# Fetching one or two of every 64 gathered tiles by single rows on SyncE and ScalarE, in a five-pass graph-network kernel

## The chip, the cores and the metric

The program runs on one core of a Trainium2 chip. The metric is the device time of one execution in microseconds (us), lower being better. Three runs of the kernel before gave 11008.3, 11008.9 and 11011.33 us, a median of 11008.9 us. The profile is of one further execution of the same program.

## The reference, cut to what matters

The kernel computes a chain of four graph layers on 12500 nodes with 64 features and 212500 directed edges. Five times the features of each edge's source node are summed at its destination node:

```python
def _sage_conv(x, src, dst, W_l, b_l, W_r):            # twice: 64 -> 128 -> 128 features
    agg = segment_sum(x[src], dst)
    deg = segment_sum(ones, dst)
    return agg / maximum(deg, 1) @ W_l + b_l + x @ W_r
h = relu(layernorm(x)); x = x + sage(h)                # relu(conv0), relu(conv1), then @ W_out
h = relu(layernorm(x)); x = x + sheaf(h)               # msg = Fve^T Fue h[src] * norm, summed by dst
h = relu(layernorm(x)); x = x + linear(h)              # cat(h[dst], h[src]-h[dst]) @ W.T + b, mean by dst
h = relu(layernorm(x)); x = x + gin(h)                 # msg = relu(h[src] + edge_attr @ We.T + be)
```

So there are five edge passes, which the kernel names SAGE0, SAGE1, SHEAF, LINEAR and GIN. Each has the same pattern: gather one row of a node table per edge, and add the rows by destination.

## The kernel before, in words

The edges are sorted by destination. They are padded to 208 groups of 8 tiles of 128 edges (1664 tiles), and 8 groups make an octet, so a pass has 26 octets of 64 tiles. The nodes are cut into 25 chunks of 512.

**The edge work.** For each tile GpSimd starts one indirect DMA (`gather`, called at line 807), which brings the 128 source rows of the tile from the pass's table in HBM (`tab_h0`, `tab_h1`, `tab_sheaf`, `tab_h3`, `tab_h4`; the profile prints most of them as `tab_h`) into one slot of a ring of four groups (`ringS` twice, `srcI`, `dstI`). The row numbers lie in `ixS`, of which SyncE reloads one half every four groups (`refill`, line 704). Before it gathers a group GpSimd waits with `held` (line 358, a helper for waits) until TensorE has summed the group four places back, whose slot it writes. VectorE builds 8 one-hot matrices per group (line 1517 is its helper for every operation), TensorE multiplies the 8 tiles with them and adds them up in PSUM (`tile_sums`; line 1157 is its helper `mm`; `group_sums` has the waits in front), and VectorE adds the result to `acc`. In GIN the rows first meet an edge term: VectorE adds, ScalarE takes relu into `msg`, and TensorE sums `msg`.

**The node work.** The work on node chunk j is spread as pieces over octet 3+j of the same pass. On ScalarE these are `stage` (two copies into `stH` and `stA`, line 858), `std` (line 911), `relu_rows` (line 931) and `put` (a copy of a transposed block). On SyncE they are stores of a chunk (`store_h1`, `store_xr` and so on, line 572). The next pass starts when the last chunk of its table is stored. Loops run over octets in hardware (`Fori`); octets 0 to 2 have no node piece, and two more chunks come after the last octet.

**Order.** Each engine runs its own program in written order, and meets the others at semaphores only. `summed[h]` counts sums of even (h=0) and odd (h=1) groups, `landed[r]` counts gathers landed in slot r. Nothing reorders the work.

**Start.** SyncE loads weights, stores the sorted edge numbers as `tab_src`, loads both halves of `ixS`, and then runs `spread_rows`, which writes the block-diagonal weights `w2bd` and `webd` and the table `tab_rel`. GpSimd waits for the stores of `tab_h0` and starts with SAGE0.

Of the kernel before, what the change touches and what calls it, by code (L numbers as in the profile page):

```python
# [26 lines left out]
SAGE0, SAGE1, SHEAF, LINEAR, GIN = range(5)  # L27

# [34 lines left out]
def gnn_kernel(nc, x, src, dst, edge_attr_16, W_l0, W_r0, b_l0, W_l1, W_r1, b_l1, W_out, b_out,  # L63
# [19 lines left out]
    with ctx:  # L83
# [21 lines left out]
        tab_rel = nc.dram_tensor("tab_rel", (NRT * P, P), BF16, kind="Internal").ap()  # L105
        tab_src = nc.dram_tensor("tab_src", (P, (NG + 4) * UT), I32, kind="Internal").ap()
# [87 lines left out]
        negp = sb("negp", [P, 1])  # L194
        onesB = sb("onesB", [1, P], BF16)
# [104 lines left out]
        attr_in = pair("attr_in")  # L300
        onehot_ready, summed, added, msg_ready = pair("onehot_ready"), pair("summed"), pair("added"), pair("msg_ready")
# [132 lines left out]
        class Group:  # L434
# [25 lines left out]

            def landed(self, k):
                return self.scaled(16 * UT * 2, 16 * UT * (self.c // 4 + 1 + NQUAD * k))
# [39 lines left out]
        def _(sp):  # L502
# [189 lines left out]
            def sorted_():  # L692
                B = fast

                def refill(k, e):

                    half_ = 1 if e.s == 0 else 0
                    column = e.scaled(OCT * UT, (e.c + 4) * UT)  # L700
                    done = e.scaled(16 * UT * 2, 16 * UT * ((e.c + 4) // OCT + e.c // OCT + NQUAD * k))
                    for r in range(4):
                        held(sp, sp_turns, (landed[r], done))
                    sp.dma_start(ixS[half_][:, :], tab_src[:, bass.ds(column, 4 * UT)])\
                        .then_inc(index_ready[half_], 16)
# [18 lines left out]

                def edges(k, each, early, late):
# [3 lines left out]
                    def octet(u, c0, j, first=False, last=False):  # L729
                        for s in range(OCT):  # L730
                            e = Group(u, c0 + s)
                            if each:
                                each(e, not last)
                            if s == 0:
                                if not first:
                                    refill(k, e)
                                if j is not None and early:
                                    early(j, B)
                            if s == 4:
                                refill(k, e)  # L740
                                if j is not None and late:
                                    late(j, B)
# [16 lines left out]
                for k in range(2):  # L759
                    sp.dma_start(ixS[k][:, :], tab_src[:, k * 4 * UT:(k + 1) * 4 * UT]).then_inc(index_ready[k], 16)  # L760
                spread_rows()
                edges(SAGE0, None, store_h1, None)
# [17 lines left out]
                sp.wait_ge(index_ready[0], 16 * (1 + NOCT * (GIN + 1)))  # L780

# [4 lines left out]
        def _(pool):  # L786
# [44 lines left out]
            def sorted_():  # L831
                def octet(k, tab, width, u, c0, first=False):
                    for s in range(OCT):
# [7 lines left out]
                        for t in range(UT):  # L841
# [14 lines left out]
        def _(act):  # L856
# [193 lines left out]
            def sorted_():  # L1050
# [8 lines left out]
                def rows1(j):  # L1059
                    stage(1, j, C + 1, C, octet_sums(SAGE0, j))  # L1060
                    keep_h1(j, B)

                nodes(rows1)
# [66 lines left out]
                nodes(rows4)  # L1130
# [24 lines left out]
        def _(pe):  # L1155
# [166 lines left out]
            def tile_sums(h, lhs, M, place=None):  # L1322
                place = sums[h] if place is None else place
                for u in range(UT):
                    last = mm(place[0:M, :], lhs[:, u, 0:M], onehot[h][:, u, :], start=(u == 0), stop=(u == UT - 1))
# [186 lines left out]
        def _(dve):  # L1512
# [585 lines left out]
            def sorted_():  # L2098
# [4 lines left out]
                for t in ring[2:]:  # L2103
                    v.memset(t[:, :, C:C + 1], 1.0)
                def window_start(e):
# [99 lines left out]
                def with_edges(e):  # L2205
# [3 lines left out]
                    tt(relu_in, ring[e.r][:, :, 0:C], edgeP.rearrange("p (t f) -> p t f", f=C), ALU.add)\  # L2209
                        .then_inc(pre_relu, 1)  # L2210
# [30 lines left out]
```

## Time and profile before

| What | Value |
|---|---|
| Median of three runs | 11008.9 us |
| The profiled execution: its own time | 11012.68 us |
| The profiled execution: its span | 11010.9 us, on core 0 |
| Mean granted TensorE clock over the span | 0.662 of full speed |
| GpSimd (POOL) busy | 7875.0 us, 72% |
| TensorE busy, weight loads | 6041.8 us, 55%; 5069.3 us, 46% |
| VectorE busy | 4546.7 us, 41% |
| ScalarE busy | 2102.2 us, 19% |
| DMA | 38 GB/s over the span, queues up to 15.2% busy |

A row of the profile names the line, the engine, the operation, the tile written and the tiles read. A row with several numbers divided by strokes has minimum, median and maximum. A queue name such as SPq stands for the engine that starts the transfers. A number in square brackets is the idle time ahead of the instruction, with what released it.

### The profile page before, as it was taken

The numbers are of one execution on the slowest core, as the hardware profiler recorded it, in microseconds if no ns is written. First come the engines' busy times: TensorE is split into PE (matmuls) and PEld (weight loads), VectorE is DVE, ScalarE is ACT, GpSimd is POOL, SyncE is SP. The second block draws the span as 40 slices with busy tenths as digits, with TensorE's granted clock in tenths as the row PEclk, the third lists the DMA queues.
The fourth block names the chain that finished last, engine by engine and source line by source line (L and its number), as shares of the span: only waits on it lengthen the run. The fifth ranks groups of instructions, "written<-read, shape, count | busy, mean of one in ns | idle before, by whom it ended". The sixth has DMA issues, their size and how long they took to land.

```text
span 11010.9 us, 126775 instructions
## 1 busy us (share of the span) xinstructions
PE 6041.8 (55%) x33212; PEld 5069.3 (46%) x33212; DVE 4546.7 (41%) x11012; ACT 2102.2 (19%) x5704; POOL 7875.0 (72%) x8331
## 2 busy tenths in 40 slices
PE   3555555535555555777777774344444455555556
PEld 3444444434444444666666664333333333333334
DVE  5444444413333333888888884122222222222222
ACT  1000000000000001666666662000000001111111
POOL 4777777677777775766666665777777767777775
PEclk7666666656666666887878876566565666666665
DMA  4111111122222221211111111111111111111111
GB/s 54 30 30 31 29 30 30 28 52 59 57 58 58 58 59 42 43 42 41 41 41 41 41 41 28 28 29 28 29 28 28 29 30 33 33 33 33 33 33 37
DMA packets 573210, 420.63 MB, mean 38 GB/s; under 512 B 399785, under 2 KB 439533, under 8 KB 572989
## 3 DMA queue, kind: packets, MB, share of 16 engines
q0 software_dynamic: 266240, 354.95, 15.2%
q1 hardware_dynamic: 293741, 60.29, 2.8%
q10 hardware_dynamic: 13008, 3.28, 0.2%
q14 instruction: 185, 1.52, 0.0%
q8 instruction: 36, 0.59, 0.0%
HBM read 386.36 MB, written 31.53 MB: 38 GB/s over the span
## 4 chain that ended last, share of the span: by engine, by line
POOL 56%; issue 25%; DVE 9%; PE 6%; ACT 3%; DVEq 1%; DMA 0%; POOLq 0%; SPq 0%; ACTq 0%
POOL ringS L807 28%; POOL dstI L807 14%; POOL srcI L807 13%; PE psA L1157 4%; ACT onehot L1094 1%; DVE prod L1517 1%; DVE psB L1517 1%; PE psD L1157 1%; DVE vecs L1517 1%; DVEq L2106 1%; DVE vecA L1517 1%; PE psB L1157 1%; DVE psB L1695 1%; DVE rest L1517 1%; DVE sc L1661 0%
## 5 line engine op out<-in xcount | busy, mean ns | idle before, releaser
L807 POOL DMA_INDIRECT ringS<-tab_h,ixS x3328 | 3142.9, 944 | 1239.1 <-issue 1019.7
L1157 PE MATMUL psA<-onehot,msg 128*64 128x128 f32 x6656 | 1432.6, 405 | 1148.7 <-DVE onehot L1517 825.9
L1517 DVE TENSOR_TENSOR acc<-acc,psA 64x128 f32 (+2 forms) x1040 | 293.7, 282 | 4247.3 <-PE psA L1157 4131.4
L1157 PE MATMUL psA<-onehot,ringS 128*65 128x128 f32 (+2 forms) x4992 | 1118.7, 417 | 1652.7 <-DMA ringS<-tab_h,ixS 945.2
L1157 PEld LDWEIGHTS psA<-onehot,msg 128*64 128x64 f32 x6656 | 1293.1, 217 | 1401.3 <-issue 1399.4
L807 POOL DMA_INDIRECT dstI<-tab_h,ixS x1664 | 1574.0, 946 | 507.1 <-issue 506.8
L807 POOL DMA_INDIRECT srcI<-tab_h,ixS x1664 | 1574.0, 946 | 507.1 <-issue 506.8
L1157 PEld LDWEIGHTS psA<-onehot,ringS 128*65 128x65 f32 (+2 forms) x4992 | 1028.7, 259 | 1720.5 <-issue 1720.1
L1517 DVE TENSOR_TENSOR onehot<-psD,rel 128x1024 f32<-128x1024 f32 x832 | 1015.5, 1221 | 251.4 <-issue 251.3
L807 POOL DMA_INDIRECT ringS<-tab_sheaf,ixS x832 | 791.6, 951 | 454.7 <-issue 241.4
L1157 PE MATMUL psA<-onehot,dstI 128*65 128x128 f32 (+2 forms) x2496 | 555.3, 414 | 795.6 <-DMA dstI<-tab_h,ixS 429.4
L1157 PE MATMUL psA<-onehot,srcI 128*65 128x128 f32 (+2 forms) x2496 | 558.4, 416 | 773.4 <-DVE onehot L1517 526.5
L1157 PEld LDWEIGHTS psA<-onehot,dstI 128*65 128x65 f32 (+2 forms) x2496 | 507.9, 255 | 834.8 <-issue 834.8
L1157 PEld LDWEIGHTS psA<-onehot,srcI 128*65 128x65 f32 (+2 forms) x2496 | 512.1, 258 | 808.6 <-issue 808.6
L858 ACT ACTIVATE stH<-hT 64x512 f32 (+3 forms) x75 | 47.2, 629 | 3409.4 <-DVE acc L1517 3409.4
L807 POOL DMA_INDIRECT srcI<-tab_sheaf,ixS x416 | 395.0, 949 | 231.9 <-issue 140.6
L1517 DVE TENSOR_TENSOR work<-psD,shared 128x1024 bf16<-128x1024 f32 x416 | 490.0, 1220 | 118.1 <-issue 118.1
L1094 ACT ACTIVATE onehot<-iotaB,nrel 128x128 f32<-128x128 bf16 x1664 | 508.6, 388 | 6.8
L807 POOL DMA_INDIRECT dstI<-tab_sheaf,ixS x416 | 395.7, 951 | 129.3 <-issue 125.1
L1157 PE MATMUL psA<-onehot,rest 128*64 128x128 f32 x3328 | 475.9, 305 | 0.0
L1157 PEld LDWEIGHTS psA<-onehot,rest 128*64 128x64 f32 x3328 | 463.5, 162 | 0.0
L1157 PE MATMUL psC<-webd,hreT 128*128 128x512 f32 x416 | 314.7, 848 | 95.3 <-ACT hreT L858 95.3
(249 smaller groups left out, 8134.6 us busy)
## 6 DMA issues: line engine op xcount, KB each, us to landing
ringS<-tab_h,ixS POOLq DMA_INDIRECT x3328
srcI<-tab_h,ixS POOLq DMA_INDIRECT x1664
dstI<-tab_h,ixS POOLq DMA_INDIRECT x1664
ringS<-tab_sheaf,ixS POOLq DMA_INDIRECT x832
attr<-in_edge_attr SPq DMA_DIRECT2D x207, 64.0 KB, 1.8
srcI<-tab_sheaf,ixS POOLq DMA_INDIRECT x416
dstI<-tab_sheaf,ixS POOLq DMA_INDIRECT x416
tab_h<-srcI SPq DMA_DIRECT2D x25, 256.0 KB
```

What stands on the lines that cost most here:

```text
L807: pool.indirect_dma_start(slot, None, table[:, :], bass.IndirectOffsetOnAxis(ap=index, axis=0))\
L858: return nc.scalar.activation(out_, in_, ACT.Copy)
L1094: last = nc.scalar.activation(onehot[h][:, u, :], iotaB[:, :], ACT.Abs, bias=nrel[h][:, u:u + 1])
L1157: return nc.tensor.matmul(out_, lhsT, rhs, start=start, stop=stop)
L1517: return v.tensor_tensor(out_, a, b, op)
L1695: ch.add(v.reciprocal(inverse, sc[2][:, 0:S, :]))
L2106: return dve.value_load(winI[0:1, bass.ds(e.index(), 1)], min_val=0, max_val=N - P)
```

## The change

In SAGE0, SAGE1, LINEAR and GIN (`BESIDE`) GpSimd no longer gathers the last tile of each octet; in SAGE0 and LINEAR (`ABOVE`) it also leaves out the tile before it. SyncE brings the last tile into a buffer `side` by 128 transfers of one row each, and ScalarE brings the other into a buffer `above` in the same way. The row numbers are read into registers, 32 at a time (16 in GIN), and each transfer takes its address from a register. TensorE waits for all 128 rows of each buffer before it sums the octet's last group; in GIN VectorE waits for them. The refetch of a buffer begins after the sum of the octet before. The row numbers come from two small tables, `tab_side` and `tab_above`, which four more transfers fill at the start, ahead of `spread_rows`.

```diff
+BESIDE = (SAGE0, SAGE1, LINEAR, GIN)
+ABOVE = (SAGE0, LINEAR)
...
+        rowsI = sb("rowsI", [33, P], I32)
+        sideI, aboveI = rowsI[0:1, :], rowsI[32:33, :]
+        side = sb("side", [P, HID])
+        above = sb("above", [P, C + 1])
...
+                def beside(k, e, first, last):
+                    table, width = {SAGE0: (tab_h0, C), SAGE1: (tab_h1, HID), LINEAR: (tab_h3, C), GIN: (tab_h4, C)}[k]
+                    for p in range(first, last, min(32, last - first)):
+                        half_, at_ = divmod(p, P // 2)
+                        if p == 0:
+                            if k and isinstance(e.u, int) and e.c < OCT:
+                                held(sp, sp_turns, (stored, stores(B, k, NCH)))
+                            held(sp, sp_turns, (summed[1], Group(e.u, e.c - e.s + OCT - 1).pairs(NPAIR * k - 2)))
+                        if at_ == 0:
+                            held(sp, sp_turns, (side_index[half_], e.octet(16, 16 * (1 + NOCT * BESIDE.index(k)))))
+                        n = min(32, last - p)
+                        _, rows_ = nc.values_load_multi_w_load_instructions(sideI[:, p:p + n], engines=[sp.engine])
+                        for r, row in enumerate(rows_):
+                            sp.dma_start(side[p + r:p + r + 1, 0:width], table[bass.ds(row, 1), 0:width])\
+                                .then_inc(side_in[k][half_], 16)
+                        if at_ + n == P // 2:
+                            side_indices(half_, bass.ds(e.octet(1, 1), 1))
...
                             if each:
                                 each(e, not last)
+                                if k in BESIDE:
+                                    beside(k, e, s * (P // OCT), (s + 1) * (P // OCT))
                             if s == 0:
                                 if not first:
                                     refill(k, e)
+                                if k in BESIDE and not each:
+                                    beside(k, e, 0, P // 2)
                                 if j is not None and early:
                                     early(j, B)
                             if s == 4:
                                 refill(k, e)
+                                if k in BESIDE and not each:
+                                    beside(k, e, P // 2, P)
...
+                for n, t in ((1, tab_side), (2, tab_above)):
+                    of = tab_src[:, 0:NG * UT].rearrange("p (q t) -> p q t", t=OCT * UT)[:, :, OCT * UT - n]
+                    sp.dma_start(t[0:NOCT, :].rearrange("q p -> p q"), of).then_inc(side_stored, 16)
+                    sp.dma_start(t[NOCT:NOCT + 1, :].rearrange("q p -> p q"), of[:, 0:1]).then_inc(side_stored, 16)
                 spread_rows()
+                sp.wait_ge(side_stored, 64)
...
-                        for t in range(UT):
+                        for t in range(UT - (s == OCT - 1) * ((k in BESIDE) + (k in ABOVE))):
...
+                def fetch(k, e, first, last):
...
+                        if p == 0:
+                            held(act, act_turns, (summed[1], Group(e.u, e.c + OCT - 1).pairs(NPAIR * k - 2)))
...
+                        _, rows_ = nc.values_load_multi_w_load_instructions(aboveI[:, p:p + 32], engines=[act.engine])
+                        for r, row in enumerate(rows_):
+                            act.dma_start(above[p + r:p + r + 1, 0:C], table[bass.ds(row, 1), 0:C])\
+                                .then_inc(above_in[k][half_], 16)
...
-                def rows1(j):
+                def rows1(j, some):
                     stage(1, j, C + 1, C, octet_sums(SAGE0, j))
-                    keep_h1(j, B)
+                    some(0, 32)
+                    relu_rows(1, j, B)
+                    some(32, 96)
+                    put(1, j, "hid_T", hT[:, chunk(j)], turnP, "hid_T_copied")
+                    some(96, 128)
...
-                def rows4(j):
+                def rows4(j, some):
                     stage(4, j, C, C, octet_sums(LINEAR, j))
-                    keep_h4(j)
+                    std(4, j)
+                    some(0, 64)
+                    put(4, j, "ln_T", acc[0:C, chunk(j)], turnP[0:C, :], "ln_T_copied")
+                    some(64, 128)
...
                 def group_sums(k, e, lhs, M, place=None):
                     held(pe, pe_turns, (onehot_ready[e.h], e.pairs(1 + NPAIR * k)), (added[e.h], e.summed(k)))
-                    tile_sums(e.h, lhs, M, place)
+                    apart = k in BESIDE and k != GIN and e.s == OCT - 1
+                    if apart:
+                        held(pe, pe_turns, *((side_in[k][half_], e.octet(16 * P // 2, 16 * P // 2)) for half_ in range(2)))
+                    others = {UT - 1: side} if apart else {}
+                    if apart and k in ABOVE:
+                        held(pe, pe_turns, *((above_in[k][half_], e.octet(16 * P // 2, 16 * P // 2)) for half_ in range(2)))
+                        others[UT - 2] = above
+                    tile_sums(e.h, lhs, M, place, others)
...
-                    tt(relu_in, ring[e.r][:, :, 0:C], edgeP.rearrange("p (t f) -> p t f", f=C), ALU.add)\
-                        .then_inc(pre_relu, 1)
...
+                        for half_ in range(2):
+                            dve.wait_ge(side_in[GIN][half_], e.octet(16 * P // 2, 16 * P // 2))
+                        tt(relu_in[:, n, :], side[:, 0:C], of_edges[:, n, :], ALU.add)
+                    tt(relu_in[:, 0:n, :], ring[e.r][:, 0:n, 0:C], of_edges[:, 0:n, :], ALU.add).then_inc(pre_relu, 1)
```

The line numbers of the changed program differ: the gather at line 807 stands at 868 there, ScalarE's helper 858 at 919, `held` 358 at 371.

GpSimd's loop over the octets of SAGE0, before; a row is one or more instructions that read alike, `x16` being 16 matching ones in turn:

```order
L849 UNCONDITIONAL_BRANCH
L849 ISA
L358 ISA
L807 DMA ringS<-tab_h,ixS 128x64 x16
L358 REGISTER_ALU
L807 DMA srcI<-tab_h,ixS 128x64 x8
L807 DMA dstI<-tab_h,ixS 128x64 x8
L358 REGISTER_ALU
L807 DMA ringS<-tab_h,ixS 128x64 x16
L358 REGISTER_ALU
L807 DMA srcI<-tab_h,ixS 128x64 x8
L807 DMA dstI<-tab_h,ixS 128x64 x8
```

And of the changed kernel:

```order
L910 UNCONDITIONAL_BRANCH
L910 ISA
L371 ISA
L868 DMA ringS<-tab_h,ixS 128x64 x16
L371 REGISTER_ALU
L868 DMA srcI<-tab_h,ixS 128x64 x8
L868 DMA dstI<-tab_h,ixS 128x64 x8
L371 REGISTER_ALU
L868 DMA ringS<-tab_h,ixS 128x64 x16
L371 REGISTER_ALU
L868 DMA srcI<-tab_h,ixS 128x64 x8
L868 DMA dstI<-tab_h,ixS 128x64 x6
```

The last group of the octet has six gathers instead of eight, and nothing else on GpSimd moves.

ScalarE's loop over the octets of LINEAR, before, with the semaphores that an instruction waits for; `acc<-psC` is the copy of `put`:

```order
L358 REGISTER_ALU [waits added1,added0]
L858 ISA [waits mixed]
L858 ACTIVATE stH<-hT 64x512
L858 REGISTER_ALU
L858 ACTIVATE stA<-acc 64x512
L910 REGISTER_ALU
L911 ACTIVATE lnS<-lnS 128x4 [waits var]
L858 ACTIVATE acc<-psC 64x512 [waits ln_T]
```

And of the changed kernel, where `rowsI` holds the row numbers:

```order
L919 ACTIVATE stA<-acc 64x512
L971 REGISTER_ALU
L972 ACTIVATE lnS<-lnS 128x4 [waits var]
L371 ISA [waits summed1]
L1133 TENSOR_LOAD rowsI [waits above_index0]
L1135 ISA
L1135 DMA above<-tab_h 1x64
...
L1122 ISA
L1122 DMA rowsI<-tab_above 1x64
L919 ACTIVATE acc<-psC 64x512 [waits ln_T]
L1133 TENSOR_LOAD rowsI [waits above_index1]
```

All 64 row transfers of the first half come between `std` and the copy of `put`, and 64 more after that copy, so `put` now stands behind a wait for TensorE's last sum (`summed1`) and 64 transfers.

SyncE's loop over the octets of SAGE0, before, where `tab_h<-srcI` is the store of a chunk:

```order
L704 ISA [waits landed0,landed1,landed2,landed3]
L704 DMA ixS<-tab_src 128x32
L358 REGISTER_ALU
L572 ISA [waits hid]
L572 DMA tab_h<-srcI 128x4x128
L358 REGISTER_ALU
L704 ISA [waits landed0,landed1,landed2,landed3]
L704 DMA ixS<-tab_src 128x32
```

And of the changed kernel:

```order
L724 ISA [waits landed3]
L724 DMA ixS<-tab_src 128x32
L371 ISA
L371 ISA [waits summed1]
L761 TENSOR_LOAD rowsI [waits side_index0]
L763 ISA
L763 DMA side<-tab_h 1x64
...
L593 ISA [waits hid]
L593 DMA tab_h<-srcI 128x4x128
...
L724 DMA ixS<-tab_src 128x32
L761 TENSOR_LOAD rowsI [waits side_index1]
```

The store of a chunk and the second refill of `ixS` now each stand behind 64 row transfers and two register loads.

## Rows read from the trace of the kernel before

**Rows 1.** the page: busy time by engine, then the chain's shares.

```profile
PE 6041.8 (55%) x33212; PEld 5069.3 (46%) x33212; DVE 4546.7 (41%) x11012; ACT 2102.2 (19%) x5704; POOL 7875.0 (72%) x8331
...
POOL 56%; issue 25%; DVE 9%; PE 6%; ACT 3%; DVEq 1%; DMA 0%; POOLq 0%; SPq 0%; ACTq 0%
```

**Rows 2.** GpSimd in SAGE0 and in LINEAR: stretch us, busy us, instructions, clock, DMA share, GB/s.

```profile
91.00:2176.00 2085.00, 1571.15 (x1664) 0.63 0.15 30
...
6756.00:8834.00 2078.00, 1571.20 (x1664) 0.60 0.15 28
```

**Rows 3.** GpSimd's gathers in LINEAR by line: busy, mean ns, idle before.

```profile
L807 POOL DMA_INDIRECT ringS<-tab_h,ixS x721 | 680.2, 943 | 219.7 <-issue 219.7
```

**Rows 4.** timeline of a LINEAR octet, TensorE: start, length, what, idle before.

```profile
7557.00 3.65 PE L1157 MATMUL psA<-onehot,dstI 128*64 128x128 f32 x16 [6.26 <-DMA dstI<-tab_h,ixS]
7567.08 3.65 PE L1157 MATMUL psA<-onehot,ringS 128*64 128x128 f32 x16 [6.43 <-DMA ringS<-tab_h,ixS]
```

**Rows 5.** the same octet, VectorE.

```profile
7560.89 0.28 DVE L1517 TENSOR_TENSOR acc<-acc,psA 64x128 f32 x1 [7.92 <-PE psA L1157]
7562.28 1.23 DVE L1517 TENSOR_TENSOR onehot<-psD,rel 128x1024 f32<-128x1024 f32 x1 [1.11 <-issue]
```

**Rows 6.** the same octet, ScalarE.

```profile
7561.50 0.63 ACT L858 ACTIVATE stH<-hT 64x512 f32 x1 [47.08 <-DVE acc L1517]
...
7578.99 0.20 ACT L911 ACTIVATE lnS<-lnS 128x4 f32<-128x4 f32 x1 [16.34 <-DVE lnS L1821]
```

**Rows 7.** one-row weight loads: min/median/max ns, first and last start.

```profile
L552 SPq DMA_DIRECT2D narrow<-in_L_gnn_mlp_b x17: 246/252/418, 52.5 to 78.6; - x17
```

**Rows 8.** SyncE's instructions of line 711 in SHEAF, ns.

```profile
L711 SPq DMA_DIRECT2D shared<-tab_rel x208: 274/279/316, 4385.9 to 6681.1; - x104
L711 SPq FUSED_REGOPS  x192: 37/51/77, 4452.4 to 6680.9; - x192
L711 SPq MOVE shared<-tab_rel x192: 29/29/29, 4452.5 to 6681.0; - x192
```

**Rows 9.** from issue to landing of those copies, us.

```profile
DMA to landing us min/median/max: 1.4/1.5/2.5
```

**Rows 10.** SyncE's load of one register from SBUF, ns.

```profile
L712 SPq TENSOR_LOAD <-winI x208: 426/436/506, 4386.3 to 6681.5; - x104
```

**Rows 11.** SyncE's stores of 128 KB in SAGE1, ns.

```profile
L572 SPq DMA_DIRECT2D tab_xr<-dstI x25: 381/386/421, 2489.6 to 4364.9; - x25
```

**Rows 12.** ScalarE's stores of 256 KB at the start, ns.

```profile
L866 ACTq DMA_DIRECT2D tab_h<-ringS x13: 366/366/404, 19.1 to 82.4; - x13
```

**Rows 13.** timeline of a SAGE0 octet, ScalarE.

```profile
903.89 0.63 ACT L858 ACTIVATE stH<-hT 64x512 f32 x1 [52.19 <-DVE acc L1517]
...
924.33 0.63 ACT L931 ACTIVATE srcI<-srcI 128x512 f32<-128x512 f32 x1 [19.28 <-DVE srcI L1517]
```

**Rows 14.** timeline of a SAGE1 octet, SyncE.

```profile
3047.51 0.39 SPq L572 DMA_DIRECT2D tab_xr<-dstI  x1
3053.11 0.36 SPq L704 DMA_DIRECT2D ixS<-tab_src  x1
```

**Rows 15.** timeline of a GIN group, VectorE and ScalarE.

```profile
9748.36 0.69 DVE L1517 TENSOR_TENSOR work<-dstI,psC 128x512 f32<-128x512 f32 x1 [4.08 <-DMA dstI<-tab_h,ixS]
...
9749.15 0.63 ACT L1138 ACTIVATE msg<-work 128x512 f32<-128x512 f32 x1 [4.56 <-DVE work L1517]
```

**Rows 16.** timeline of SyncE's queue at the start.

```profile
57.11 8.69 SPq L552 DMA_DIRECT2D narrow<-in_L_gnn_W  x4
...
73.94 4.87 SPq L552 DMA_DIRECT2D narrow<-in_L_gnn_mlp_b  x16
...
99.39 0.60 SPq L558 DMA_DIRECT2D webd<-weT  x1
100.03 12.51 SPq L563 DMA_DIRECT2D tab_rel<-hreT  x13
```

**Rows 17.** timeline at SAGE0's first groups, GpSimd.

```profile
138.13 0.94 POOL L807 DMA_INDIRECT ringS<-tab_h,ixS  x1 [7.30 <-issue]
```

More of the change, by code:

```diff
@@ L459, in summed, with octet, landed_by @@
                 return self.pairs(1 + NPAIR * k)
+            def octet(self, per, const):
+                return self.scaled(per, per * (self.c // OCT) + const)
+            def landed_by(self, k, r, turns):
+                of = [16 * UT * 2 - 16 * (r == 3) * ((pass_ in BESIDE) + (pass_ in ABOVE)) for pass_ in range(k + 1)]
+                return self.octet(of[k], NOCT * sum(of[:k]) + (0, 16 * UT, of[k])[turns])
             def landed(self, k):
-                return self.scaled(16 * UT * 2, 16 * UT * (self.c // 4 + 1 + NQUAD * k))
+                return self.landed_by(k, self.r, self.s // 4 + 1)
             def nth(self, const):
@@ L780, in sorted_ @@
                 sp.wait_ge(index_ready[0], 16 * (1 + NOCT * (GIN + 1)))
+                for k in range(2):
+                    sp.wait_ge(side_index[k], 16 * (1 + NOCT * len(BESIDE)))
             by_windows(sp, spread, sorted_)
@@ new lines, in fetching @@
+                def fetching(k, body):
+                    fetch(k, Group(0, 0), 0, P)
+                    with act.Fori(0, LEAD - 1) as u:
+                        fetch(k, Group(u, OCT), 0, P)
+                    with act.Fori(0, CI) as j:
+                        body(j, lambda first, last: fetch(k, Group(j, OCT * LEAD), first, last))
+                    for j in range(CI, NCH):
+                        body(j, lambda first, last: None)
+                def rows1(j, some):
+                    stage(1, j, C + 1, C, octet_sums(SAGE0, j))
+                    some(0, 32)
[3 more added lines that the diff above has]
+                    some(96, 128)
@@ L1064, in sorted_ @@
+                act.wait_ge(side_stored, 64)
+                for k in range(2):
+                    above_indices(k, slice(0, 1))
+                for k in range(2):
+                    act.wait_ge(stored0[k], 16 * ((len(SPANS) + 1 - k) // 2))
+                fetching(SAGE0, rows1)
                 degrees()
@@ L1320, in attribute_product, with tile_sums @@
                 mm(edgeP, hreT[:, 0:P], webd[:, :]).then_inc(edge_ready, 1)
-            def tile_sums(h, lhs, M, place=None):
+            def tile_sums(h, lhs, M, place=None, others={}):
                 place = sums[h] if place is None else place
                 for u in range(UT):
-                    last = mm(place[0:M, :], lhs[:, u, 0:M], onehot[h][:, u, :], start=(u == 0), stop=(u == UT - 1))
+                    rows_ = others[u][:, 0:M] if u in others else lhs[:, u, 0:M]
+                    last = mm(place[0:M, :], rows_, onehot[h][:, u, :], start=(u == 0), stop=(u == UT - 1))
                 last.then_inc(summed[h], 1)
```

37 lines of the change are left out of this document (33 added, 4 removed).

## The prediction, made before the changed kernel ran

> **What bounds the kernel now.** I read the page first. GpSimd is the busiest engine, and the chain that ended last lies on it for 56%, with another 25% called "issue" [rows 1]. "Issue" is time in which nothing that the trace shows was waited for, so the next view is GpSimd's stretch in two of the four passes that change: 1664 gathers in 2085 and in 2078 us [rows 2]. The view by lines splits this: a gather is busy for 943 ns, and ahead of 721 of them lie 219.7 us of idle time, 305 ns each, all of it "issue" [rows 3]. 943 + 305 = 1248 ns a gather, times 1664 makes 2077 us, the whole of LINEAR's stretch. In SAGE0 8 us more are there, of which 7.30 are one wait at the start [rows 17]. So these passes are a queue of gathers that waits for nobody, and 64 of them, an octet, take 79.9 us. The other engines keep up: in a LINEAR octet TensorE had idled 6.26 us for a gather before its sum [rows 4], and VectorE 7.92 us for that sum [rows 5].
>
> **What is removed.** 62 gathers take 77.4 us and 63 take 78.65. If the rows come in time, an octet loses 2.5 us in SAGE0 and LINEAR and 1.25 in SAGE1 and GIN; over 26 octets that is 65, 65, 32.5 and 32.5 us. SHEAF stays. Whether they come in time is the whole question, because there is one buffer of each kind: its refetch starts after the sum of group 7 of the octet before and must land before the next such sum. The first row of a buffer, 128 transfers, the landing and the sum form a cycle that must be shorter than 77.4 or 78.65 us, or else SyncE or ScalarE paces the pass.
>
> **The price of a row.** No trace of before has a row transfer with a register address, so I put one together. The transfer of one row with a fixed address takes SyncE 252 ns [rows 7]. An address from a register adds two instructions, as in the copies of `tab_rel`: 37 to 51 ns and 29 [rows 8]. Between SyncE's instructions lie 0.04 us (99.39 + 0.60 to 100.03 in [rows 16]), three times in a row. 252 + 37 + 29 + 120 = 0.44 us; 128 rows take 56.3. For ScalarE I take 0.43, 55.0 us, since its transfer instruction costs 366 ns [rows 12] where SyncE's of half the size costs 386 [rows 11]. From below the bound is 0.30: 16 fixed rows in 4.87 us [rows 16]. From above it is 0.53: the longest `tab_rel` copy and the longer register operation, 316 + 51 + 29 + 120 = 0.52 and a little for the 77 ns maximum [rows 8].
>
> **The price of a register load.** This is the least known term. The row numbers enter registers 32 at a time, four loads per buffer (in GIN eight of 16). The trace has only loads of one value, 436 ns [rows 10]. A register operation with one result more takes 51 instead of 37 ns [rows 8]; with 14 ns for each further value a load takes L = 0.436 + 31 x 0.014 = 0.87, say 0.85 us, and one of 16 0.65. The bounds are 0.44 (further values free) and 32 x 0.436 = 14 us (each paid in full). I take 0.85, since the one instruction spends most of its time on something that is paid once, as 436 ns for a single value against 37 to 51 for an operation on registers suggests.
>
> The Trainium skill, "Runtime: NRT & Kernel Launch", section "Instruction fetch mechanics", speaks against this: such a load costs about 200 ns for each register, even in bulk. It speaks there of loads from HBM, while these come from SBUF, and no row here shows a load of several. By it L would be an estimated 6.4 us, and the sum would end near 12,430 us.
>
> **The cycles.** I count from the end of a sum of group 7.
> - SyncE in SAGE0: 56.3 for rows, 4L, one store and two refills at 0.36 to 0.39 [rows 14], two fetches of row numbers at 0.25, six waits at 0.04, a landing of 1.5 [rows 9], and TensorE's wake and sum, 0.3 + 3.65 [rows 4]: 64 + 4L = 67.4. The store waits for `relu_rows`, which 64 rows of SyncE cover. 10 us remain. SAGE1 has its further stores behind the last row, so about 65 + 4L = 68.4, also below 78.65.
> - SyncE in GIN: eight loads of attributes and two refills at 0.36, rows, waits, landing, then VectorE's addition 0.69, ScalarE's relu 0.63 [rows 15] and the sum: 68 + 8 x 0.65 = 73.2, below 78.65.
> - ScalarE in SAGE0: `stage` and 32 rows take until about 17 us, and `relu_rows` comes at 924.33, 21.3 us after the sum that precedes `stage` (903.89 less a wake of 0.85) [rows 13], so 32 rows fit before it. Behind it stand 96 rows, three loads, `put`, landing and sum: 21.3 + 0.6 + 41.3 + 2.6 + 0.6 + 1.5 + 3.95 = 71.8, below 77.4.
> - ScalarE in LINEAR: here all 128 rows stand behind `std`. Its start hangs on the first sum of the octet: in the trace the sum of group 0 ended at 7567.08 + 3.65, and `std` came 8.26 us later [rows 4, 6]. Group 0's rows are gathered while TensorE waits for the two buffers, so that sum then follows as soon as VectorE allows: the addition, then the one-hots that end at 7563.51, 2.9 us after the sum of group 7 [rows 5], then 3.65, so `std` comes at 6.6 + 8.3 = 14.9 us. `stage`, at 7561.50, lies before it [rows 6]. Then 0.55 for `std`, 55.0, 4L, `put` and two fetches 0.8, landing 1.5, sum 3.95: 76.7 + 4L = 80.1 us. That is more than 77.4, and 0.2 more than the octet of before. TensorE waits there for `above`, and GpSimd, which runs at most four groups ahead, waits for TensorE.
>
> So in LINEAR the wait for ScalarE takes the place of the gathers: 23 octets x 0.2 = +4.6; the three octets without node work gain 2.5 each, -7.5. The rest of the new work is hidden by the gathers, as long as the cycles hold.
>
> **The start.** Four transfers precede `spread_rows`. Two go over 26 x 128 single values; four loads of 4096 single values took 8.69 us, 2.2 each [rows 16]. Two at 2.2 and two small ones at 0.3 to 0.6 are +5 us, if `tab_rel` comes later by as much and the first sum with it; that GpSimd's only wait stands there [rows 17] speaks for this. Bounds are 0 and 9.
>
> **Sum.** -65 (SAGE0) - 32.5 (SAGE1) - 32.5 (GIN) - 3 (LINEAR) + 5 = -128 us, against the profiled execution's own time of 11012.7, which is 3.8 above the median of 11008.9 and 1.8 above its span. 11012.7 - 128 = 10,885 us.
>
> **Rivals.**
> - All is hidden. If a row costs ScalarE 0.41 or less, LINEAR's cycle is under 77.4 and gains its 65 too: -190, 10,823 us. For it: 16 fixed rows took 0.30 each [rows 16]. Against it: the two register instructions are certain. Chance 0.25.
> - The register loads are paid by the value, and the kernel gets slower. The cycles grow by 4 us for each us of L. First LINEAR pays, 4 x 23 us for each, then SAGE0 from L = 2.7 and GIN from L = 2.6. At L = 2.2 (57 ns for each further value) the sum is zero; at 3 it is +170, 11,180 us; at half a single load for each value, 7 us, SAGE0 adds 335, SAGE1 356, GIN 439, LINEAR 617: 12,765 us. For it: one value costs 436 ns [rows 10]. Against it: that duration is the only one there is. Chance 0.27.
> - Rows at 0.48, what a copy of `tab_rel` with its two instructions takes (279 + 51 + 29 + 120). LINEAR's cycle grows to 86.5 and costs 6.6 x 23 - 7.5 = +144, and the other three passes still gain 130: +19, about 11,032, within what I call the same or just above. At 0.53 it is +430, 11,440. For it: the middle of [rows 8]. Against it: those copies carry eight rows' worth of data, and the weight rows of [rows 7] are cheaper. Chance 0.13.
> - The change may not do what it says if GpSimd's next gathers wait for TensorE anyway; the trace has no such wait within these passes but the one at the start [rows 17]. With the start's price only, +5. Chance 0.03.
>
> **How the numbers follow.** The forecast has 0.32; its own range, with rows from 0.42 to 0.45 and L up to 1.3, is 10,830 to 10,960. A measurement of this kernel can tell about 0.2%, 22 us, from no change. Faster: the forecast, the first rival, and 0.03 of the others, 0.60. Same: 0.03 and 0.05 of the third, 0.08. Slower: 0.32. The range begins below the first rival, at 10,805, for a start that costs nothing and more, and ends at 11,280, an L of about 3.5; the far end of the second rival, some 0.17, stays outside.
>
> **What the trace of after will show.** GpSimd's rows in SAGE0 should stand in 2085 - 65 + 5 us. LINEAR's timeline should show GpSimd idle once in an octet behind TensorE, TensorE's last sum behind ScalarE's transfers, and octets of about 80 us; if they are 77.4, the first rival holds. The duration of a 32-value load is one row: under 1.3 us the forecast stands, above 2.2 the sign turns. The start of a row to that of the next on SyncE should be 0.44 us. SAGE1 and GIN should have no wait of GpSimd; one there would mean that a cycle was summed wrongly, in GIN where SyncE's row transfers stand ahead of the next group's attributes.

## The result, and the profile after

The changed kernel took 10957.97 us, the median of 7 runs (10942.2 to 10986.65), against 11011.33 us of the kernel before beside it. The ratio is 0.9956, with a 95% interval of 0.9946 to 0.9966: some 49 us, 0.44%, faster. The forecast was 128 us faster, 10,885. The sign and the range held; the size was 2.6 times too large.

The profiled execution took 10981.5 us, with a span of 10979.7 where before had 11010.9. It is one of the longer of the seven executions, so the stretches below add up to 31 us and not to 49. Two lines of its page answer to [rows 1]: busy time by engine, and the chain that ended last.

```profile
PE 6070.2 (55%) x33212; PEld 5076.2 (46%) x33212; DVE 4547.5 (41%) x11040; ACT 2101.7 (19%) x5704; POOL 7722.4 (70%) x8175
...
POOL 29%; issue 22%; PE 18%; DVE 15%; ACTq 10%; DVEq 3%; ACT 3%; DMA 1%; SPq 0%; POOLq 0%
```

GpSimd lost 152.6 us of busy time, but the span lost 31.2. The chain no longer lies mostly on GpSimd: 56% have become 29%, and TensorE, VectorE and ScalarE's queue (ACTq, its transfers) have taken the place. So something else now paces part of the kernel.

Where that is, GpSimd's first gather of each pass tells. First the kernel before (SAGE1, SHEAF, LINEAR, GIN), then the changed one: start, length, what, and in brackets the idle time ahead of it.

```profile
2211.53 0.94 POOL L807 DMA_INDIRECT ringS<-tab_h,ixS  x1 [34.76 <-DMA tab_h<-srcI]
...
4377.09 0.94 POOL L807 DMA_INDIRECT ringS<-tab_sheaf,ixS  x1 [82.11 <-DMA tab_parts<-shared]
...
6755.72 0.94 POOL L807 DMA_INDIRECT ringS<-tab_h,ixS  x1 [62.43 <-DMA tab_h<-dstI]
...
8868.24 0.94 POOL L807 DMA_INDIRECT ringS<-tab_h,ixS  x1 [33.41 <-DMA tab_h<-srcI]
```

```profile
2204.54 0.94 POOL L868 DMA_INDIRECT ringS<-tab_h,ixS  x1 [53.23 <-DMA tab_h<-srcI]
...
4337.75 0.94 POOL L868 DMA_INDIRECT ringS<-tab_sheaf,ixS  x1 [84.35 <-DMA tab_parts<-shared]
...
6716.73 0.94 POOL L868 DMA_INDIRECT ringS<-tab_h,ixS  x1 [62.58 <-DMA tab_h<-dstI]
...
8869.98 0.94 POOL L868 DMA_INDIRECT ringS<-tab_h,ixS  x1 [58.50 <-DMA tab_h<-srcI]
```

From first gather to first gather, with 91.04 and 91.16 us as the first of all and the span as the end, the stretches are:

| Stretch from | before, us | changed, us | difference | predicted |
|---|---|---|---|---|
| SAGE0 | 2120.5 | 2113.4 | -7.1 | -60 (with the start) |
| SAGE1 | 2165.6 | 2133.2 | -32.4 | -32.5 |
| SHEAF | 2378.6 | 2379.0 | +0.4 | 0 |
| LINEAR | 2112.5 | 2153.3 | +40.8 | -3 |
| GIN to the end | 2142.7 | 2109.7 | -33.0 | -32.5 |

SAGE1 and GIN came as predicted. SAGE0 and LINEAR did not, and these are the two in which ScalarE fetches too. In both, GpSimd's wait for the next table grew, from 34.76 to 53.23 and from 33.41 to 58.50 us: its own gathers had ended, but the sums had not.

**The prices.** The instructions of a row on SyncE, then the transfer on ScalarE, the register loads of ScalarE, and those of SyncE, 32 values up to LINEAR and 16 in GIN (nanoseconds, least/median/most):

```profile
L763 SPq FUSED_REGOPS  x13312: 37/37/52, 146.3 to 10913.4; - x199
L763 SPq MOVE side<-tab_h x13312: 29/29/41, 146.4 to 10913.5; - x199
L763 SPq DMA_DIRECT2D side<-tab_h x13312: 224/228/315, 146.5 to 10913.6; - x199
```

```profile
L1135 ACTq DMA_DIRECT2D above<-tab_h x6656: 228/229/548, 154.1 to 8837.5; - x196
```

```profile
L1133 ACTq TENSOR_LOAD <-rowsI x208: 2103/2146/2605, 151.8 to 8822.7; - x104
```

```profile
L761 SPq TENSOR_LOAD <-rowsI x312: 1890/2112/2338, 144.2 to 8809.2; - x156
...
L761 SPq TENSOR_LOAD <-rowsI x203: 1131/1167/1193, 8904.3 to 10896.0; - x102
```

A row is 37 + 29 + 228 ns and the gaps; from the start of one transfer to that of the next the mean is 0.42 us on SyncE and 0.40 on ScalarE. A load of 32 values takes 2.11 and 2.15 us, where 0.85 was taken; one of 16 takes 1.17 for 0.65.

**LINEAR.** TensorE around the last sum of an octet, then ScalarE in the same octet:

```profile
7743.43 3.13 PE L1263 MATMUL psA<-onehot,srcI 128*64 128x128 f32 x16 [2.47 <-DVE onehot L1631]
7773.09 2.79 PE L1263 MATMUL psA<-onehot,dstI 128*64 128x128 f32 x12 [26.52 <-DMA above<-tab_h]
...
7779.72 3.65 PE L1263 MATMUL psA<-onehot,ringS 128*64 128x128 f32 x16 [2.99 <-DVE onehot L1631]
```

```profile
7711.04 0.21 ACT L972 ACTIVATE lnS<-lnS 128x4 f32<-128x4 f32 x1 [14.40 <-DVE lnS L1935]
7713.57 27.80 ACTq L1135 DMA_DIRECT2D above<-tab_h  x64
...
7741.90 0.59 ACT L919 ACTIVATE acc<-psC 64x512 f32 x1 [30.66 <-PE psA L1263]
7744.29 27.75 ACTq L1135 DMA_DIRECT2D above<-tab_h  x64
...
7777.58 0.63 ACT L919 ACTIVATE stH<-hT 64x512 f32 x1 [35.08 <-DVE acc L1631]
...
7793.12 0.20 ACT L972 ACTIVATE lnS<-lnS 128x4 f32<-128x4 f32 x1 [14.39 <-DVE lnS L1935]
```

TensorE stands for 26.52 us before the last sum and waits for `above`. ScalarE's cycle runs from `std` at 7711.04 through a load, 64 rows with another load in 27.80 us, `put`, and 64 rows more, to the next `stage` at 7777.58 and `std` at 7793.12: 82.1 us, where 80.1 was predicted and 77.4 are needed. This sets the pass. The whole execution's line for this wait of TensorE (us in total, times, longest) and the chain from 7100 to 8600 us say the same:

```profile
PE psA L1263 <- DMA above<-tab_h: 579.2, 23, 28.5
```

```profile
by line: ACTq L1135 46.9%; issue 17.6%; ACTq L1133 10.9%; PE psA L1263 8.7%; PE psB L1263 5.8%; DVE dstI L1631 2.1%; DMA above<-tab_h 1.7%; DVE onehot L1631 1.6%; DVEq L2222 0.7%; DVE X L1631 0.5%; DVE srcI L1631 0.5%; DVE lnS L1933 0.5%; D
```

TensorE waits once in each of the 23 octets with node work, and the chain lies for 46.9% on ScalarE's transfers (L1135) and for 10.9% on its register loads (L1133). GpSimd, which needs the slots that TensorE frees, so waits for ScalarE in the end.

**SAGE0.** Here TensorE waits for no row; its 23 waits for `above` all lie in LINEAR. The start of the program first, on SyncE, and then GpSimd's first wait:

```profile
90.06 0.69 SPq L813 DMA_DIRECT2D tab_side<-tab_src  x1
90.80 3.44 SPq L814 DMA_DIRECT2D tab_side<-tab_src  x1
94.28 1.25 SPq L813 DMA_DIRECT2D tab_above<-tab_src  x1
95.58 16.92 SPq L814 DMA_DIRECT2D tab_above<-tab_src  x1
112.54 0.60 SPq L578 DMA_DIRECT2D w2bd<-w2T  x1
```

```profile
166.34 0.94 POOL L868 DMA_INDIRECT ringS<-tab_h,ixS  x1 [35.38 <-issue]
```

The four added transfers hold SyncE from 90.06 to 112.54, 22 us. `tab_rel`, whose first landing comes behind them, is late by so much and more: the first sum moves from 133.69 to 161.87, 28 us, and GpSimd's wait of 7.30 us [rows 17] becomes 35.38. Then this is what a group costs in the middle of SAGE0, from the view of the chain (start, length, what):

```profile
1744.73 3.65 PE psA L1263 x16
1748.38 0.87 PE psD L1263 x8
1749.37 0.31 DVEq L2222
1749.73 0.19 DVEq L2222
...
1750.54 0.73 issue
1751.27 1.21 DVE work L1631
1752.49 1.14 DVE onehot L1631
...
1753.77 3.51 PE psA L1263 x16
```

The sum takes 3.65 us and the source counts (psD) 0.87. Then VectorE wakes, adds the counts to the histogram, makes its two comparisons for the next counts (work) and builds its one-hots, and only then comes the next sum, 9.04 us after the one before. TensorE and VectorE take turns, and with the node pieces 8 groups come to 78.5 us an octet, in every octet from the fourth on. That is less than the 79.9 of the gathers before, and more than the 77.4 now. GpSimd runs at 77.4 until it is the full four groups ahead of the sums, in this execution after 15 octets, and at 78.5 from there.

### The profile page after: what moved, and what is told of

The parts are those of the page before. It is cut to its first block, busy times and chain, and to the rows that moved or that the text cites. A ratio compares the mean times of both kernels' runs of the same rounds, so it can differ in the third digit from the quotient of the medians.

```text
span 10979.7 us, 189720 instructions
## 1 busy us (share of the span) xinstructions
PE 6070.2 (55%) x33212; PEld 5076.2 (46%) x33212; DVE 4547.5 (41%) x11040; ACT 2101.7 (19%) x5704; POOL 7722.4 (70%) x8175
## 4 chain that ended last, share of the span: by engine, by line
POOL 29%; issue 22%; PE 18%; DVE 15%; ACTq 10%; DVEq 3%; ACT 3%; DMA 1%; SPq 0%; POOLq 0%
POOL ringS L868 15%; PE psA L1263 12%; ACTq L1135 8%; POOL srcI L868 7%; POOL dstI L868 7%; DVE onehot L1631 3%; PE psB L1263 3%; DVE work L1631 3%; PE psD L1263 2%; ACTq L1133 2%; DVEq L2222 2%; ACT onehot L1194 2%; DVE prod L1631 1%; DVE psB L1631 1%; PE psC L1263 1%
## 5 line engine op out<-in xcount | busy, mean ns | idle before, releaser
L868 POOL DMA_INDIRECT dstI<-tab_h,ixS x1508 | 1424.4, 945 | 490.7 <-issue 448.8
L1263 PE MATMUL psA<-onehot,dstI 128*128 128x128 f32 (+2 forms) x2236 | 498.4, 413 | 1156.9 <-DMA above<-tab_h 579.2
L1263 PEld LDWEIGHTS psA<-onehot,dstI 128*128 128x128 f32 (+2 forms) x2236 | 448.5, 254 | 1193.2 <-issue 1193.2
```

The lines of the kernel that those rows point to most:

```text
L868: pool.indirect_dma_start(slot, None, table[:, :], bass.IndirectOffsetOnAxis(ap=index, axis=0))\
L1263: return nc.tensor.matmul(out_, lhsT, rhs, start=start, stop=stop)
```

## Experiments

Each was timed in three or more rounds beside the kernel before, which had medians of 11013 to 11028 us there, so ratios are compared rather than times. Stretch times are of the profiled execution, and are compared with the table above.

**The start.** The row numbers come straight from the stored edge numbers:

```diff
-                sp.dma_start(sideI[:, part], tab_side[row, part])
+                sp.dma_start(sideI[:, part], tab_src[part, row].rearrange("p o -> o p"))
```

The same stands for `aboveI`; the four transfers, `tab_side` and `tab_above` are gone, and the padding of `tab_src` grows from four to eight groups.

> Row numbers are read straight out of the stored edge numbers, 64 single values a fetch, so the four transfers at the start (0.69 + 3.44 + 1.25 + 16.92 us on SyncE in the trace of the changed kernel) are gone. Theory: the changed kernel's first sum came at 161.9 us instead of 133.6, and because SAGE0 is bound from its first sum to its last by the chain of VectorE and TensorE (78.5 us an octet from the fourth one), all 28 us come back: first sum at 134 to 136, SAGE0's octets still 78.5, time 28 below the changed kernel's median of 10,958, about 10,930. Rival: the late start is made up in the first octets, which take only 71 us between sums; then the time moves by less than 8 us.

Measured: 10886.11 us, ratio 0.9873 (0.9857 to 0.9890). The first sum is at 134.0, SAGE0's octets are still 78.5 between sums, and its stretch fell by 26.0 us to 2087.4, so the start is settled: the whole delay had been in the time. But the total fell by more than was expected. LINEAR lost 77 us as well, with octets of 78.4. ScalarE's rows had become cheaper there:

```profile
L1128 ACTq DMA_DIRECT2D above<-tab_h x6656: 213/213/522, 127.0 to 8733.4; - x196
```

213 ns in place of 229 makes 2 us an octet. The transfer takes 213 ns in the two programs with this edit, 222 in the two in which ScalarE fetches in one pass only, and 229 to 232 in the others; why, with the same shapes, stays open. From `stage` to `std` it took 13.4 us instead of 15.5, at a mean granted clock of 0.72 instead of 0.50 in the octets looked at; the next but one experiment shows what that is.

**LINEAR's order.**

```diff
-                    std(4, j)
-                    some(0, 64)
+                    some(0, 32)
+                    std(4, j)
+                    some(32, 64)
```

> In LINEAR 32 of ScalarE's rows stand between stage and std, where the trace shows ScalarE idle for 14.4 us. Theory: ScalarE's cycle, 82.1 us an octet, paces LINEAR; 32 rows and a register load (2.15 + 32 x 0.40 = 15 us) go into that gap, the cycle falls to about 68, and GpSimd's 62 gathers pace the pass with 77.4. LINEAR, first gather to last sum, falls from 2125 to about 2025 us, time about 100 below the changed kernel, 10,858. Rival: std, 1 us later, or SyncE's cycle (four loads of 2.05 us and 128 rows) holds the octet near 80, then under 50 us are gained.

Measured: 10893.75 us, ratio 0.9878 (0.9862 to 0.9895). LINEAR's stretch is 2053.9 us, 99.4 less, and its octets are 77.6. As the theory had it, `std` now comes 16.7 to 18.8 us after `stage`, and TensorE's 23 waits for `above` are gone. The expected 10,858 us was not reached, though. The profiled time is 89 us below the changed kernel's profiled one: gathers took 947 ns here in place of 944, and SAGE1 and GIN, which the edit leaves alone, took 12 us longer.

**SAGE0 without ScalarE's tile.**

```diff
-ABOVE = (SAGE0, LINEAR)
+ABOVE = (LINEAR,)
```

> ScalarE's second tile is kept in LINEAR alone; in SAGE0 GpSimd gathers 63 tiles of 64 and SyncE the other. Theory: SAGE0 is bound by the chain of VectorE and TensorE at 78.5 us an octet, so 63 gathers (78.65) cost at most 0.2 us an octet more: the time is the changed kernel's plus 0 to 6 us, 10,958 to 10,964. Rival: gathers or row transfers pace SAGE0; one gather more in an octet is then 1.25 x 26 = +32 us, or, if ScalarE's rows were what held SAGE0, -10 us or more.

Measured: 10923.76 us (10916.22 to 10997.45), ratio 0.9917 (0.9893 to 0.9941). As a total this missed: it is some 40 us faster than the changed kernel, not 0 to 6 slower. The stretches tell why in part. SAGE0 took 2123.8 us, 10.4 more, of which some 5 are this execution's slower gathers (947 ns in the middle against 944, 1638 times), so one gather more in each octet cost nothing like 32 us. The gain that the profile shows is LINEAR's, 2122.7 us in place of 2153.3: its rows took 222 ns here, and its octets are of two kinds, about 79.1 and 81.5 us. But this execution, at 10971.0 us, is only 10 us below the changed kernel's profiled one; the shorter executions that make the 40 us were not profiled. ScalarE in one octet of each kind, `stage` and `std`, and TensorE's windows between them (stretch, busy, granted clock, DMA share, GB/s):

```profile
7701.11 0.63 ACT L919 ACTIVATE stH<-hT 64x512 f32 x1 [34.70 <-DVE acc L1631]
...
7714.30 0.21 ACT L972 ACTIVATE lnS<-lnS 128x4 f32<-128x4 f32 x1 [12.04 <-DVE lnS L1935]
...
7780.21 0.63 ACT L919 ACTIVATE stH<-hT 64x512 f32 x1 [34.91 <-DVE acc L1631]
...
7795.76 0.21 ACT L972 ACTIVATE lnS<-lnS 128x4 f32<-128x4 f32 x1 [14.40 <-DVE lnS L1935]
```

```profile
7701.00:7714.30 13.30, 6.23 (x32) 0.63 0.12 25
7780.20:7795.80 15.60, 8.58 (x32) 0.50 0.13 26
```

With a clock of 0.63 `std` came 13.2 us after `stage`, with 0.50 (1.2 GHz throughout) 15.6. TensorE's sum and node pieces lie in that gap, and its busy time there differs by the same 2.35 us. Ahead of it TensorE had waited for `above` in both octets, for 27.68 and 25.89 us, and the clock stood at 1.2 GHz for the last 21 us of the wait and through the sums behind it. In the first octet it then rose to 2.4 GHz from 7706.1 to 7709.5, while TensorE ran its node pieces: 0.43 us a pair in place of 0.69. In the second it stayed at 1.2 GHz; what decides this stays open. LINEAR's cycle contains the gap, so a pass that GpSimd had paced now follows TensorE's clock, for at most 2.4 x 23 = 55 us.

**The chain in SAGE0.**

```diff
-                        if first:
-                            first(e)
-                        one_hot(k, e)
+                        if k == SAGE0:
+                            one_hot(k, e)
+                        if first:
+                            first(e)
+                        if k != SAGE0:
+                            one_hot(k, e)
```

`first` holds the two comparisons for the source counts.

> In SAGE0 VectorE builds a group's one-hots before the two comparisons for the source counts instead of after them. Theory: the chain from sum to sum (9.0 us a group: the sum 3.65, the counts 0.9, VectorE's addition to the histogram, its two comparisons 2.4, its one-hots 1.2) loses the 2.4 us, so TensorE no longer paces SAGE0: octets of 77.4 us between sums, no wait of GpSimd after the start, SAGE0's last sum some 29 us earlier, time about 10,929. Rival: ScalarE's rows or another wait hold SAGE0 at 78.5; then the time stays at 10,958.

Measured: 10908.75 us (10883.71 to 10961.68), ratio 0.9883 (0.9860 to 0.9907). The profiled execution is the longest of four, with LINEAR's long octets (2153.8 us); two others took 10884, and so the median fell by more than 29 us. SAGE0's stretch fell by 28.9 us to 2084.5, of which 5.0 are a first sum that came at 156.83 in place of 161.87; GpSimd's octets are 77.6 to 77.8 to the end of the pass. The view of the chain in SAGE0, first of the changed kernel (300 to 2170 us), then of this one (300 to 2100 us):

```profile
by line: PE psA L1263 36.2%; issue 15.6%; DVE work L1631 13.4%; DVE onehot L1631 11.7%; PE psD L1263 7.1%; DVEq L2222 5.4%; PE psB L1263 4.9%; PE psC L1263 1.8%; DVEq L1631 1.1%; DVE srcI L1631 1.0%; DVE hist L1631 0.6%; DVEq L2232 0.2%; DV
```

```profile
by line: POOL ringS L868 38.7%; issue 25.0%; POOL srcI L868 18.6%; POOL dstI L868 17.2%; POOLq L372 0.2%; POOLq L910 0.2%; POOLq L371 0.1%
```

TensorE's sums, 36.2%, and VectorE's comparisons (work), 13.4%, are gone from it. It lies on the gathers and the gaps between them (issue) again. The order of two steps on VectorE had been the bound.

**The changed kernel again.**

> The changed kernel again, beside the others of this call. Theory: its executions spread over some 45 us because LINEAR is paced by a cycle that holds TensorE's node pieces, and from stage to std it takes 13.4 us where TensorE's clock is granted high and 15.5 where it is low, 2.1 x 23 octets = 48 us; every execution lies 30 to 75 us below the kernel before run beside it. Rival: the spread comes from SAGE0's octets or from the start; then LINEAR has the same octets (82.1) in whichever execution is profiled.

Measured: 10976.82 us (10910.82 to 10994.58), ratio 0.9949 (0.9930 to 0.9967). The spread was wider than expected, 84 us, from 10911 to 10995, and not every execution lay 30 us below the kernel before (11013.36). The profiled one is the longest and has LINEAR's 82.1 again. So this run alone does not decide between the theory and its rival. The three shortest executions (10910.8 to 10917.4) had a mean granted clock of 0.658 to 0.662, the other seven 0.651 to 0.654, which fits the theory. The two kinds of octets above account for up to 55 us of the spread. But SAGE0 varies too, as the rival has it: its stretch was 2123.7 us here and 2113.4 in the first profile. The rest is open, since no shorter execution was profiled. The five kernels of this study in which GpSimd paces LINEAR (LINEAR's order above; below, ScalarE's tile in SAGE0 alone, the two with fewer values, and the three edits together) spread over 5 to 14 us, in four executions each.

**ScalarE's tile in SAGE0 alone.**

```diff
-ABOVE = (SAGE0, LINEAR)
+ABOVE = (SAGE0,)
```

> ScalarE's second tile is kept in SAGE0 alone; in LINEAR GpSimd gathers 63 tiles of 64. Theory: LINEAR is then paced by GpSimd at 78.65 us an octet in place of ScalarE's 80 to 82, and the last sum no longer trails the last gather by 25 us: 30 to 75 us below e0_again, with executions that agree within 15 us. Rival: the second tile in LINEAR gains its 1.25 us an octet; then 32 us slower than e0_again.

Measured: 10914.74 us (10913.36 to 10922.02), ratio 0.9913 (0.9896 to 0.9929). LINEAR's stretch is 2080.2 us, 73 less. GpSimd from 7100 to 8600 us, for the changed kernel and for this one (stretch, busy and gathers, clock, DMA share, GB/s):

```profile
7100.00:8600.00 1500.00, 1081.93 (x1146) 0.56 0.15 29
```

```profile
7100.00:8600.00 1500.00, 1134.07 (x1201) 0.59 0.16 29
```

1500 us over 1146 gathers is 1.309 us each; over 1201 it is 1.249, the pace of before. In the median, LINEAR's second tile cost more than it brought: 62 us between the two kernels. But the changed kernel's three shortest executions, 10910.8 to 10917.4, took no longer than this kernel does.

**Fewer values to a load.**

```diff
-                        _, rows_ = nc.values_load_multi_w_load_instructions(aboveI[:, p:p + 32], engines=[act.engine])
+                        _, two = nc.values_load_multi_w_load_instructions(aboveI[:, p:p + 2], engines=[act.engine])
+                        rows_ = [two[r % 2] for r in range(32)]
```

SyncE's loads were changed in the same way. The kernel leaves out the other row numbers, so its sums are over other rows.

> Each register load brings two values instead of 32 or 16, and the transfers use these two rows in turn, so the sums are over wrong rows; transfers, waits and their order stay. Theory: a load of two costs about 0.5 us instead of 2.1, ScalarE's cycle in LINEAR falls from 82.1 to about 75.6, and GpSimd paces LINEAR with 77.4: 4.7 x 23 = 108 us less there, of which a fast clock would have given some 45 anyway; SAGE0 is held by VectorE and TensorE at 78.5 as before. Time 65 to 110 below e0_again. Rival: the loads are hidden by other waits of ScalarE; then less than 20 us.

Measured: 10882.38 us, ratio 0.9885 (0.9868 to 0.9901), LINEAR's stretch 2050.5. But a row had also become cheaper, 0.34 us from start to start, so the next kernel takes `two[r % 2] + r`, which keeps a register operation in each row.

> As e5_few (two values to a register load), but each transfer takes one of the two values plus its own number in the row of 32, so that every row keeps its own address computation; again the sums are over wrong rows. In e5_few that computation fell away for 30 rows of 32, and a row took 0.34 us instead of 0.40 to 0.42, so two things had changed there. Theory: with rows at their old price and loads of 0.67 us instead of 2.15 to 2.2, ScalarE's cycle in LINEAR is 82.1 - 4 x 1.5 = 76.1 where the clock is low, still under 77.4: LINEAR's octets 77.4 to 77.9, time within 15 us of e5_few, ratio to the kernel before 0.987 to 0.990. Rival: e5_few gained by its cheaper rows; then octets of 79 to 82 remain and the ratio is 0.993 to 0.996.

Measured: 10880.05 us, ratio 0.9877 (0.9861 to 0.9894), LINEAR's stretch 2049.5, GpSimd's octets 77.4 to 77.8. A row took 0.43 us on SyncE and 0.41 on ScalarE, no less than in the changed kernel, so the gain is that of the loads. The loads of both engines in this run:

```profile
L761 SPq TENSOR_LOAD <-rowsI x520: 487/669/892, 140.1 to 10803.3; - x174
...
L1134 ACTq TENSOR_LOAD <-rowsI x208: 664/682/995, 147.5 to 8722.8; - x104
```

With two values a load takes 0.67 us, with 16 it took 1.17 and with 32 it took 2.11 ([rows 10] have 0.436 for one). From 2 values on the price grows by 36 to 59 ns for each.

**Each load twice in LINEAR.**

```diff
-                        for r, row in enumerate(rows_):
+                        for r in range(32):
+                            if r == 16 and k == LINEAR:
+                                _, rows_ = nc.values_load_multi_w_load_instructions(aboveI[:, p:p + 32], engines=[act.engine])
+                            row = rows_[r]
```

> In LINEAR ScalarE loads each 32 row numbers twice, the second time after 16 of the rows, and the rows are right. Theory: each us in ScalarE's cycle goes into LINEAR's octets in full, four loads of 2.2 us more make 90 to 91 us of 80 to 82, 8.8 x 23 = 200 us slower than the changed kernel, 11,110 to 11,190, 1.009 to 1.016 of the kernel before. Rival: part of the loads lies beside other waits of the octet; then octets under 87 us and less than 120 us.

Measured: 11181.04 us, ratio 1.0150 (1.0133 to 1.0167). LINEAR's octets are 92.0 us, 9.9 more, and the stretch is 226 us longer. The four loads put in cost their 2.24 us each and some 0.2 beside them: nothing in that cycle hides them.

**The three edits together** (the start, LINEAR's order, the chain in SAGE0).

> The three edits together: row numbers straight from the stored edge numbers, 32 of ScalarE's rows between stage and std in LINEAR, and the group one-hots first in SAGE0. Theory: GpSimd then paces all four passes, octets of 77.4 or 78.65 and no wait of GpSimd over 2 us but the one at the start (some 8 us): 28 (start) + 28 (SAGE0's chain) + 60 to 105 (LINEAR) below e0_again, which is 190 below the kernel before, 0.9828 of it. Rival: the three gains overlap, or a next wait (SyncE's cycle, ScalarE's in SAGE0 at 76) appears: ratio above 0.986.

Measured: 10821.78 us (10819.68 to 10827.94), ratio 0.9829 (0.9812 to 0.9845). GpSimd's waits for TensorE's sums ahead of `ringS` (us in total, times, longest), first in the changed kernel, then in this one:

```profile
POOL ringS L868 <- PE psA L1263: 80.8, 62, 3.4
```

```profile
POOL ringS L861 <- PE psA L1257: 1.2, 4, 0.3
```

In the changed kernel 41.9 us more lay ahead of `dstI`. Of all these waits 1.2 us are left, and SAGE0's stretch is 2053.8, LINEAR's 2049.1. The three gains add up: 26 + 28.9 + 99.4 = 154 less than 10981.5 is 10,827, and this profiled execution took 10819.7.

## Why the prediction was right and wrong

- **What bounds the kernel before**: right. Gathers left out gave 1.25 us each wherever nothing else was slower: -32.4 and -33.0 us in SAGE1 and GIN for -32.5.
- **A row**: 0.44 and 0.43 were put together, 0.42 and 0.40 measured. The sum over 128 rows was 2.5 us too high on SyncE and 4 on ScalarE; the transfer took 228 ns, not 252. ScalarE's row was even below the 0.41 us of the first rival, which all the same did not come true, as it kept the loads at 0.85 us.
- **A register load**: this term was mis-sized, 0.85 us for 2.11 to 2.15. The 14 ns for a further value came from the width of a register operation, and a value costs 36 to 59 ns to fetch. Four loads put in cost 9.9 us an octet, as the rival on the loads said: LINEAR pays first, and in full. The Trainium skill, "Runtime: NRT & Kernel Launch", section "Instruction fetch mechanics", puts a load at some 200 ns for each register even in bulk, an estimated 6.4 us for 32 values. The rows agree with it that the price grows with the values, but not on its size: for these loads from SBUF the measured 2.11 to 2.15 us decide.
- **ScalarE's cycle in LINEAR**: the step was right in kind (ScalarE paces the pass, the cycle runs over the sum, `std` and `put`) and 2 us short: loads +5.2, the way to `std` +1.5, rows -3.8, the landing and wakes some -0.9. Times 23 octets that is about the difference between -3 and +40.8. The way to `std` was taken from one octet, though it holds TensorE's work at a clock that changes.
- **SAGE0**: here a step failed. "The rest of the new work is hidden by the gathers" was worked out for SyncE and ScalarE alone. The turns of TensorE and VectorE were never summed, though the trace of before showed them: its first sums, where TensorE was catching up, follow each other every 9 us, and the second and third octet, without node pieces, took 71 and 72 us. With the node pieces the chain is 78.5, and of the 2.5 us saved in an octet only 1.4 could come. Two of those first sums in the trace of before:

```profile
133.69 3.65 PE L1157 MATMUL psA<-onehot,ringS 128*65 128x128 f32 x16 [23.15 <-DVE onehot L1517]
...
142.35 3.65 PE L1157 MATMUL psA<-onehot,ringS 128*65 128x128 f32 x16 [4.53 <-DVE onehot L1517]
```

- **The start**: mis-sized, +5 for +28. The price of four loads of single values from another place was carried over, and the last of the four held the queue for 16.92 us. It came through in full, as no gather could make it up in a pass bound by sums.
- **The sum**: in the profiled execution -65 became some -35 in SAGE0, +5 became +28, -3 became +40.8, and the two passes of SyncE alone stayed. The median lies some 23 us lower; that this is LINEAR at a higher clock is likely from the octets above, but no such execution was profiled.
- **The sign**: in part luck. With loads of 2.15 us and rows as predicted, LINEAR's cycle is 85.3 us and the pass (85.3 - 79.9) x 23 - 7.5 = 117 us slower; with SAGE0 and the start as measured the sum is then some 45 us above the kernel before. Rows that came cheaper than put together kept the change on the faster side.

## What to carry to other kernels

When the bound engine is relieved, the next bound is the slowest of all cycles in the loop, also of those that the change doesn't touch: sum the turns of each pair of engines over one iteration, and look at a place where the kernel is catching up, since it shows the pace of the rest. A single buffer that is refilled by an engine with other work makes that engine's whole cycle count, so its idle gaps should be filled first: 32 rows moved into a gap of 14 us took 99 us off LINEAR's stretch. A pass that changes from a steady pacer to a cycle with TensorE in it also takes over the spread of TensorE's clock, here 13.2 or 15.6 us for the same work.

## What the runs showed of the hardware

A load of several values from SBUF into registers took 0.67 us for 2, 1.17 for 16 and 2.11 to 2.15 for 32. Two rearranging copies of 26 x 128 single values from HBM to HBM, with two small ones, held SyncE's queue for 22 us, while fetches of 64 single values each (0.5 to 0.6 us to issue in the first experiment) did the same work in pieces without showing in the time. The same one-row transfer on ScalarE took 213 ns in two programs, 222 in two others and 229 to 232 in the rest. TensorE's node pieces in LINEAR took 0.43 us a pair at a granted clock of 1.00 and 0.69 at 0.50.
